# A vision tower with a state-space layer: the gate of y moved to VectorE, the square of the keys to ScalarE, slots and orders planned anew

## The diff under test

GpSimd loses its two wide products outside the scan. ScalarE scales y in place in the score banks `SB` instead of writing it to `y3`, and VectorE then multiplies it by `zs` into `y3`, which frees the banks. ScalarE squares the keys in place. One of the two warming matmuls of an image goes. Most slots, the assignment of the uses to the banks G0 to G2, and the order of the steps within a slot on every engine are new. The diff is cut to the moved work, the slots (some lines of one slot up or down are left out) and the first lines of the orders on GpSimd and TensorE.

```diff
-AT_WARM = (2, 5, 14, 17, 11,)
-WARM = (0, 1, 0, 0, 1,)
+AT_WARM = (17, 7, 8, 16, 7,)
+WARM = (0, 0, 1, 0, 0,)
-AT_XD = -12
-AT_XPROJ = -12
-AT_XPROJ_OUT = -12
-AT_PROJ_STORE = -12
-AT_DT_LOAD = -9
-AT_SOFT = -8
-AT_U = -7
+AT_XD = -17
+AT_XPROJ = -15
+AT_XPROJ_OUT = -13
+AT_PROJ_STORE = -16
+AT_DT_LOAD = -16
+AT_SOFT = -9
+AT_U = -8
-AT_TIMES = 2
+AT_TIMES = 1
-AT_B = (-4, -1, 0, 2,)
-AT_C = (1, 3, 2, 4,)
-AT_Y_OUT = (6, 10, 12, 18,)
+AT_B = (-13, -10, -2, -10,)
+AT_C = (-2, -7, -1, 0,)
+AT_Y_OUT = (6, 10, 12, 17,)
...
 AT_TURN_Y = 22
 AT_YG = 23
-AT_Y3 = 25
-AT_OUT = 26
+AT_Y3 = 23
+AT_OUT = 25
...
-AT_KSQ = 34
-AT_V = 34
+AT_KSQ = 35
+AT_V = 35
...
-AT_GATE_STORE = 70
-AT_GATE_LOAD = 71
+AT_GATE_STORE = 64
+AT_GATE_LOAD = 67
...
-G0_USES = {"v": AT_V, "AV2": AT_AV[2], "qk": AT_QK, "h3T2": AT_H3T2, "values": AT_VALUES, "gate": AT_GATE, "h2T": AT_H2T}
+G0_USES = {"v": AT_V, "AV2": AT_AV[2], "qk": AT_QK, "h3T2": AT_H3T2, "values": AT_VALUES, "h3T": AT_H3T, "patch0": AT_PATCH[0], "AV1": AT_AV[1], "ws": AT_WS}
...
@@ GpSimd, order of a slot: what makes the next input now comes ahead of the product with C
+                        for s, q in at(k + AT_IN):
+                            inputs(s, q, k)
...
                         for s, q in at(k + AT_TIMES):
                             times_c(s, k)
...
-                    for s, q in at(AT_KSQ):
-                        pool.wait_ge(where["k"].drained, where["k"].count("k", s))
-                        tt(ka[:], ka[:], ka[:], ALU.mult).then_inc(ksq_ready, 1)
...
-                    for s, q in at(AT_Y3):
-                        pool.wait_ge(S.drained, S.count("turn_y", s))
-                        pool.wait_ge(S.drained, S.count("z", s))
-                        tt(y3[:], y3[:], zs[:], ALU.mult).then_inc(y3_ready, 1)
@@ TensorE, order of a slot: it now begins with
                     for n in range(UNITS):
                         for s, q in at(AT_TURN_P[n]):
                             turn_probs(s, n)
                     for p in range(PAIRS):
                         for s, q in at(AT_PAIR[p]):
                             expert_pair(s, p)
@@ ScalarE
             def scale_y(s):
                 o = filled("turn_y", s)
-                if s > 0:
-                    filled("out", s - 1)
                 for c in range(IC):
-                    last = go(y3[:, c, :], o[:, c // 2, (c % 2) * T:(c % 2 + 1) * T], ACT.Identity,
-                              scale=lng[:, c:c + 1], bias=lnb[:, c:c + 1])
-                last.then_inc(S.drained, 1)
+                    mine = o[:, c // 2, (c % 2) * T:(c % 2 + 1) * T]
+                    last = go(mine, mine, ACT.Identity, scale=lng[:, c:c + 1], bias=lnb[:, c:c + 1])
+                last.then_inc(y_scaled, 1)
...
+                    for s, q in at(AT_KSQ):
+                        act.wait_ge(where["k"].drained, where["k"].count("k", s))
+                        go(ka[:], ka[:], ACT.Square).then_inc(ksq_ready, 1)
@@ VectorE
+            def gate_y(s):
+
+                dve.wait_ge(y_scaled, s + 1)
+                dve.wait_ge(S.drained, S.count("z", s))
+                if s > 0:
+                    filled("out", s - 1)
+                v.tensor_tensor(y3[:].rearrange("p (a b) t -> p a (b t)", a=2), S.tile,
+                                zs[:].rearrange("p (a b) t -> p a (b t)", a=2), ALU.mult).then_inc(S.drained, 1)
+                dve.wait_ge(S.drained, S.count("turn_y", s))
+                dve.sem_inc(y3_ready, 1)
```

More of the change, by code:

```diff
@@ L53 @@
 SLOPE = 0.2
-AT_WARM = (2, 5, 14, 17, 11,)
-WARM = (0, 1, 0, 0, 1,)
+AT_WARM = (17, 7, 8, 16, 7,)
+WARM = (0, 0, 1, 0, 0,)
 AT_LOAD = -34
-AT_PATCH = (-31, -30, -27,)
+AT_PATCH = (-30, -30, -27,)
 AT_PATCH_OUT = (-29, -29, -26,)
-AT_EMBED = -24
-AT_EMBED_OUT = -23
+AT_EMBED = -26
+AT_EMBED_OUT = -24
 AT_XB = -23
@@ L85 @@
 AT_Y_STATS = 18
-AT_Y_STD = 20
-AT_Y_NORM = 21
+AT_Y_STD = 19
+AT_Y_NORM = 20
 AT_TURN_Y = 22
 AT_YG = 23
-AT_Y3 = 25
-AT_OUT = 26
[L92 to L96, removed]
-AT_MIX = 31
-AT_RK = 32
-AT_RK_OUT = 33
-AT_KSQ = 34
-AT_V = 34
[L102 to L108, removed]
+AT_Y3 = 23
+AT_OUT = 25
+AT_OUT_STATS = 26
+AT_OUT_STD = 27
+AT_OUT_NORM = 27
+AT_H1T = 28
+AT_H1T_OUT = 27
+AT_MIX = 31
+AT_RK = 31
+AT_RK_OUT = 34
+AT_KSQ = 35
+AT_V = 35
+AT_FFN = 36
+AT_FFN_STATS = 36
+AT_FFN_STD = 39
+AT_FFN_NORM = 42
+AT_H2T = 42
+AT_H2T_OUT = 43
+AT_QK = 43
 AT_QK_OUT = 43
-AT_VALUES = 47
-AT_VALUES_OUT = 48
-AT_SCORES = (43, 45, 46, 49,)
+AT_VALUES = 49
+AT_VALUES_OUT = 50
+AT_SCORES = (44, 45, 46, 49,)
 AT_TURN_P = (48, 51, 53, 55,)
[L114 to L119, removed]
-AT_ATT = 60
[L121 to L127, removed]
-AT_TOP2 = 70
-AT_WS = 70
-AT_WS_OUT = 71
-AT_GATE_STORE = 70
-AT_GATE_LOAD = 71
-AT_H3T2 = 75
-AT_SCALE = (75, 75, 76, 77,)
-AT_PAIR = (76, 77, 78, 78,)
+AT_AV = (50, 52, 54, 59,)
+AT_PR = (44, 46, 47, 50,)
+AT_MAX = (47, 47, 50, 52,)
+AT_PROBS = (48, 48, 52, 52,)
+AT_PT = (49, 52, 54, 56,)
+AT_MEET = (51, 54, 55, 59,)
+AT_ATT = 60
+AT_ATT_STD = 61
+AT_ATT_NORM = 62
+AT_H3T = 62
+AT_H3T_OUT = 64
+AT_GATE = 67
+AT_GATE_IN = 68
+AT_GATE_EXP = 69
+AT_TOP2 = 70
+AT_WS = 72
+AT_WS_OUT = 73
+AT_GATE_STORE = 64
+AT_GATE_LOAD = 67
+AT_H3T2 = 76
+AT_SCALE = (75, 76, 76, 78,)
+AT_PAIR = (77, 78, 78, 79,)
 AT_ACC_OUT = 80
 AT_MOE_T = 86
-AT_MOE_STATS = 88
-AT_MOE_STD = 89
-AT_MOE_NORM = 89
+AT_MOE_STATS = 87
+AT_MOE_STD = 88
+AT_MOE_NORM = 87
 AT_STORE = AT_MOE_NORM + 1
@@ L424, in at @@
                         return live(b, par, g, slot)
+                    for s, q in at(AT_GATE_LOAD):
+                        spread_gates(s)
                     for ng in range(GC):
@@ L430, in step @@
                             spread_rows(s, Cb[:, n0:n0 + NG, :], 1 + STATES + n0, NG, C_landed[ng])
[L431 to L437, removed]
+                    for s, q in at(AT_PROJ_STORE):
+                        store_proj(s)
                     for ng in range(GC):
@@ L442, in step @@
                             spread_rows(s, Bb[:, n0:n0 + NG, :], 1 + n0, NG, B_landed[ng])
-                    for s, q in at(AT_PROJ_STORE):
-                        store_proj(s)
+                    for s, q in at(AT_DT_LOAD):
+                        after(sp, dt_ready, s)
+                        spread_rows(s, dtin[:].rearrange("p (o t) -> p o t", o=1), 0, 1, dtin_landed)
                     for s, q in at(AT_STORE):
                         store_out(s)
-                    for s, q in at(AT_GATE_LOAD):
-                        spread_gates(s)
+                    for s, q in at(AT_LOAD):
+                        load(s)
+                    for s, q in at(AT_GATE_STORE):
+                        store_gates(s)
             for dst, src in loads:
@@ L501, in step @@
                     for k in range(GROUPS):
+                        for s, q in at(k + AT_IN):
+                            inputs(s, q, k)
+                    for s, q in at(AT_MOE_STD):
+                        inverse_std(s, "moe")
+                    for s, q in at(AT_OUT_STD):
+                        inverse_std(s, "out")
+                    for s, q in at(AT_U):
+                        make_u(s, q)
+                    for k in range(GROUPS):
                         for s, q in at(k + AT_TIMES):
                             times_c(s, k)
+                    for s, q in at(AT_Y_STD):
+                        inverse_std(s, "y")
                     for s, q in at(AT_ATT_STD):
                         inverse_std(s, "att")
[L506 to L512, removed]
-                    for s, q in at(AT_KSQ):
-                        pool.wait_ge(where["k"].drained, where["k"].count("k", s))
-                        tt(ka[:], ka[:], ka[:], ALU.mult).then_inc(ksq_ready, 1)
                     for s, q in at(AT_FFN_STD):
                         inverse_std(s, "ffn")
[L518 to L521, removed]
-                    for s, q in at(AT_Y3):
-                        pool.wait_ge(S.drained, S.count("turn_y", s))
-                        pool.wait_ge(S.drained, S.count("z", s))
-                        tt(y3[:], y3[:], zs[:], ALU.mult).then_inc(y3_ready, 1)
             nc.gpsimd.memset(h1T[:, :, 0:1], 0.0).then_inc(zeros_ready, 1)
@@ L741, in at @@
                         return live(b, par, g, slot)
[L743 to L781, removed]
                     for n in range(UNITS):
@@ L787, in step @@
                             expert_pair(s, p)
-                    for s, q in at(AT_WARM[3]):
-                        keep_busy(WARM[3])
                     for s, q in at(AT_WARM[2]):
                         keep_busy(WARM[2])
+                    for s, q in at(AT_QK):
+                        queries_keys(s)
+                    for s, q in at(AT_XB):
+                        pe.wait_ge(where["embed"].drained, where["embed"].count("embed", s))
+                        project_in(s, hT[q], "xb", 0)
+                    for s, q in at(AT_RK):
+                        pe.wait_ge(mix_step, 4 * (s + 1))
```

(233 more changed lines are left out.)

6 lines of the change are left out of this document (4 added, 2 removed).

## The program it belongs to

```python
h = patches(x) @ W.T + b                                   # 196 tokens x 256
# 1: state-space layer, 512 inner channels, 16 states, 4 taps
xb, z = split(h @ in_proj.T);  xb = silu(conv4(xb))
dt_in, B, C = split(xb @ x_proj.T);  dt = softplus(dt_in * dt_w + dt_b)
state[t] = exp(dt * A) * state[t-1] + xb * dt * B          # scan over tokens
y = sum_states(state * C) + xb * D_param
y = layernorm(y) * ln_g + ln_b
y = y * silu(z)                                            # the gate of y
h = layernorm(h + y @ out_w.T)
# 2: channel mix
r = sigmoid(xr @ W_r.T);  k = xk @ W_k.T                   # xr, xk: mixes of a token and the one before
h = layernorm(h + r * (square(relu(k)) @ W_v.T))           # the square of the keys
# 3: attention, 8 heads, leaky scores, softmax
h = layernorm(h + gamma * attention(h) + h)
# 4: 8 experts, top 2
h = layernorm(h + sum_e(gate_e * (h @ We_e.T + be_e)))
```

## Baseline

| | |
|---|---|
| median of 3 runs | 4683.52 us (4680.42 to 4685.36) |
| the profiled execution | 4687.52 us, span 4685.5 us |
| TensorE busy (matmul) | 4386.0 us, 94% |
| GpSimd busy | 4332.2 us, 92% |
| VectorE busy | 3726.6 us, 80% |
| ScalarE busy | 3705.0 us, 79% |
| mean granted clock of TensorE | 0.978 |
| the chain that ended last | PE 33%, ACT 29%, DVE 23%, issue 7%, POOL 5% |

### One profiled run, no edit

The page is one execution under the profiler, slowest core; times in us unless marked ns, Lnnn a source line. Parts: engine busy times, 40 slices in busy tenths (PEclk is TensorE's granted clock), DMA queues, the critical chain, the costliest instruction groups (busy, mean ns, idle before and its releaser), DMA issues.

```text
span 4685.5 us, 92000 instructions
## 1 busy us (share of the span) xinstructions
PE 4386.0 (94%) x31744; PEld 3882.0 (83%) x31744; DVE 3726.6 (80%) x7504; ACT 3705.0 (79%) x8898; POOL 4332.2 (92%) x3272
## 2 busy tenths in 40 slices
PE   4689999999999999999999999999999999999998
PEld 3578888888888888888888888888888888888777
DVE  3578888888888888888888888888888888888753
ACT  4688888888888888888888888888888888888752
POOL 4999999999999999999999999999999999999950
PEclk8799999999999999999999999999999999999987
DMA  4223233223223223223323323323322322322200
GB/s 101 64 68 77 61 76 86 58 71 86 60 74 81 62 76 78 67 70 78 72 67 76 75 64 76 84 58 73 86 59 71 85 61 75 80 65 72 68 18 28
DMA packets 730607, 328.77 MB, mean 70 GB/s; under 512 B 631542, under 2 KB 655392, under 8 KB 729888
## 3 DMA queue, kind: packets, MB, share of 16 engines
q1 hardware_dynamic: 730144, 322.89, 27.9%
HBM read 307.88 MB, written 14.90 MB: 69 GB/s over the span
## 4 chain that ended last, share of the span: by engine, by line
PE 33%; ACT 29%; DVE 23%; issue 7%; POOL 5%; DMA 1%; SPq 1%; ACTq 0%; DVEq 0%; POOLq 0%
PE G L719 15%; DVE X L1089 9%; ACT dA L892 8%; PE YB L599 5%; DVE xbs L1066 4%; PE SB L576 4%; PE SB L668 3%; ACT pT L971 3%; PE G L639 3%; POOL X L482 2%; POOL X L472 2%; ACT y L907 2%; ACT xbs L849 2%; ACT dt L880 2%; ACT ysb L926 2%
## 5 line engine op out<-in xcount | busy, mean ns | idle before, releaser
L1089 DVE TENSOR_TENSOR_SCAN X<-dA,X 128x392 f32<-128x392 f32 x2048 | 1873.3, 957 | 370.2 <-ACT dA L892 327.1
L482 POOL TENSOR_TENSOR X<-X,Cb 128x784 f32<-128x784 f32 x1024 | 1896.9, 1852 | 24.9 <-DVE X L1089 24.6
L472 POOL TENSOR_TENSOR X<-u,Bb 128x784 f32<-128x784 f32 x1024 | 1898.9, 1854 | 7.0 <-DMA Bb<-proj_rows 6.8
L892 ACT ACTIVATE dA<-dt,negA 128x195 f32<-128x195 f32 x4096 | 1519.4, 418 | 144.5 <-DVE X L1089 122.0
L599 PE MATMUL YB<-idn,X 128*98 128x128 f32 x8192 | 1074.5, 276 | 40.1 <-POOL X L482 40.0
L599 PEld LDWEIGHTS YB<-idn,X 128*98 128x98 f32 x8192 | 912.1, 129 | 96.1 <-POOL X L482 50.9
L719 PE MATMUL G<-hg,we 128*128 128x196 f32 x4096 | 723.5, 333 | 7.4 <-DVE hg L1205 7.4
L719 PEld LDWEIGHTS G<-hg,we 128*128 128x128 f32 x4096 | 680.5, 192 | 46.5 <-issue 45.0
L576 PE MATMUL SB<-hT,win 128*128 128x196 f32 x2048 | 373.6, 335 | 34.8 <-ACT hT L840 34.4
L691 PEld LDWEIGHTS G<-vs,pT 98*98 98x98 f32 x4096 | 401.4, 172 | 3.8 <-ACT pT L971 2.4
L691 PE MATMUL G<-vs,pT 98*98 98x33 f32 x4096 | 395.7, 252 | 1.9 <-ACT pT L971 1.9
(11 more groups left out here) (145 smaller groups left out, 6621.8 us busy)
## 6 DMA issues: line engine op xcount, KB each, us to landing
Bb<-proj_rows SPq DMA_DIRECT2D x256, 392.0 KB, 4.3
Cb<-proj_rows SPq DMA_DIRECT2D x256, 392.0 KB, 4.9
Gb<-gate_rows SPq DMA_DIRECT2D x64, 784.0 KB, 4.5
px<-in_x SPq DMA_DIRECT2D x1024, 36.8 KB
out<-ob SPq DMA_DIRECT2D x64, 196.0 KB
dtin<-proj_rows SPq DMA_DIRECT2D x64, 98.0 KB, 3.1
we<-in_w_e SPq DMA_DIRECT2D x1, 2048.0 KB
proj_rows<-pj SPq DMA_DIRECT2D x64, 25.3 KB
```

What stands on the lines that cost most here:

```text
L472: tt(X[(GROUPS * s + g) % RING][:], u[q % 2][:, c:c + 1, :].broadcast_to([P, NG, T]), Bb[:, NG * ng:NG * (ng + 1), :], ALU.mult).then_inc( ...
L482: tt(t[:], t[:], Cb[:, n0:n0 + NG, :], ALU.mult).then_inc(prod_ready, 1)
L892: last = go(dA[i % DRING][:, j, 1:T], dt_[q % 2][:, c, 1:T], ACT.Exp, scale=negA[:, c, n:n + 1])
L1089: v.tensor_tensor_scan(t, dA[i % DRING].rearrange("p n t -> p (n t)"), t, 0.0, ALU.mult, ALU.add).then_inc(scan_done, 1)
```

## Timing with the edit

Faster: a run takes 3.1% less time than it did.

The new kernel takes 4539.7 us (median of 4 runs, 4529.74 to 4542.14) against 4684.44 us for the kernel before, run beside it: 145 us less, a ratio of 0.9687 with a 95% interval of 0.9669 to 0.9704. The range of the prediction ended at 4550 us. The profiled execution has a span of 4528.0 us and a mean granted clock of 0.979, where before had 0.978.

The account below looks back on a forecast made before the run. The prediction took TensorE to bound the kernel: 66.8 us of work plus about 1.7 us of gaps make 68.5 us per image, 1.1 us less, about 70 us over 64 images; 4683.5 less 70 is 4613 us, range 4550 to 4690.

Parts of the forecast that it names:

- what goes off GpSimd and what it costs elsewhere: Two products, 1845 and 841 ns per image, leave GpSimd; ScalarE gets about 0.48 us, VectorE about 0.96 us.
- The lower end of GpSimd's own time: GpSimd alone could run an image in about 65.7 to 67 us, most of its wait for ScalarE's keys gone.
- the step that TensorE sets the new pace: TensorE's work of 66.8 us per image plus about 1.7 us of gaps gives 68.5 us, 1.1 us less.
- the third of a microsecond: On TensorE, one warming matmul fewer takes about this much off its 67.1 us of work per image.
- The floor of 4510 us: Kernel time if all of TensorE's gaps went, which the prediction said in-order engines won't reach.
- The way to the other side: Score banks held longer stall TensorE by 2 us or more per image: about 4720 us; chance of slower 0.10.

## Review

### Why the prediction was right in its direction and wrong in its size

**The main cause is the load of GpSimd, in a plan in which nothing else holds the kernel.** In the new plan, with both products put back on GpSimd alone, the kernel took 4703.9 us against 4539.7: moving 171.8 us of GpSimd's work gave 164 us. With one more product on it that nobody waits for, 65.3 us in all, the kernel took 4595.7 us, 56 more. In the four kernels of the new plan that differ in GpSimd's load (both products on it, the product that nobody waits for, the square of the keys alone, none) an image takes GpSimd's work and 2.1 to 2.3 us (67.6 + 2.2, 66.0 + 2.3, 65.9 + 2.2, 65.0 + 2.1). The time measured fits this sum: 69.6 us per image before, 67.1 after, 2.5 us x 64 = 160 us, near the 157.5 us between the two profiled spans (4685.5 and 4528.0 us).

**Right: what goes off GpSimd and what it costs elsewhere.** The prediction took 2.69 us per image off GpSimd, put 0.48 us on ScalarE and 0.96 us on VectorE, and held both below 90% busy. The square took 534 ns, the gate 968 ns, and the two engines came to 864 and 881 of 1000 us. The Trainium skill, page GPSIMD Engine Reference, section Engine selection, advises VectorE for elementwise work, with GpSimd about 2x slower on products of two inputs. Here the same 128x784 product took 1846 ns on GpSimd and 968 ns on VectorE, where one operand comes from PSUM: 1.9 times, so the trace agrees. Nor did the new product slow GpSimd's own: its two products of the scan took 1854 and 1852 ns on average before and 1856 and 1854 ns after, and the longest single one went from 1888 to 1896 ns. The Trainium skill, page SBUF — State Buffer, section Who interferes with whom, says that a VectorE instruction with at most one SBUF input, outside its two-port modes, does not contend with GpSimd. The gate reads one operand from PSUM, and this trace agrees with that. The lower end of GpSimd's own time, 65.7 us per image, was too low: its wait for the keys (78.2 us over the run) did go, but its waits for the loads of B and C rose from 6.8 to 75.4 us, and its idle time stayed at about 2 us per image.

**Wrong: the step that TensorE sets the new pace, with about 1.7 us of gaps per image.** From it came 68.5 us per image and 4613 us. The 1.1 us of gaps too many are 70 us over 64 images, nearly all of the 73 us by which the forecast missed. The prediction had GpSimd alone at 65.7 to 67 us per image, and the kernel came to 67.1. TensorE's busy time was sized well, 66.5 us against a predicted 66.8, but its gaps did not stay at 1.7 us; they shrank from 2.5 to 0.6 us. The prediction gave no reason for 1.7 us, and in the new plan with both products back on GpSimd they are 2.7 us: their size follows from how long GpSimd takes. With a second warming matmul put back, 21.7 us of TensorE's work in all, the kernel took 4539.5 us, no more than without it. So TensorE at 99% busy was not the limit, and the third of a microsecond that the prediction credited to the missing warming matmul was worth nothing that can be told from the spread of the runs. The floor of 4510 us, called out of reach, was missed by only 30 us.

**Missing: that the gain needs the new plan.** The prediction treated the new slots and orders as a source of gaps only. With the products moved and the old slots and orders kept, the kernel took 4749.5 us, 1.4% more than before. GpSimd then had 65.1 us of work in an image of 70.7 us and waited for VectorE in 71 of 1000 us. The chain of before had hinted at it: GpSimd was 5% of it, TensorE 33%, ScalarE 29%, VectorE 23%. The runs read as if two limits had lain side by side near 69.6 us before, GpSimd's load and a loop through the other engines, with the change lifting both; which steps form that loop was not shown. The new plan without the moves gave nothing either: 4703.9 us, 0.46% more than before. Each alone loses, both together give 145 us.

**The way to the other side** was that the score banks stay taken longer until TensorE stalls by 2 us per image and the time is about 4720 us (2 us more on each of 64 images would be 128 us, or 4741 us on top of 4613). In the new plan TensorE's whole idle is 0.6 us per image, and its transposes of probabilities wait for the gate of y in 9.1 us over the run. In the old plan with the products moved the time did come out above before, and this wait was there, with 35.9 us over the run, 0.6 us per image. But TensorE's idle grew by only 0.3 us per image; the rest is slower matmuls (67.9 us busy instead of 67.2), in a run whose granted clock was 0.968 against 0.978, and 0.79 in one 20 us window.

**Open** is which steps of the plan carry it. With one drain moved a slot later, which removed a ScalarE wait of 4.05 us per image, the old plan with the products moved stayed where it was (4745.3 us against 4749.5). With VectorE's old order in the new slots the kernel took 5135.9 us, with its new order in the old slots, the products moved, 5052.6 us, and with ScalarE's new order in them 5428.1 us.

### What to carry to other kernels

When two engines are both above 96% busy, their shares do not tell which one sets the pace: put a small piece of work that nobody waits for on each, and see which one is paid for. Here 21.7 us more on TensorE at 99% cost nothing measurable, and 65.3 us more on GpSimd at 97% cost 56 us. The chain is only a hint: with that extra work on TensorE, 66% of the chain ran through TensorE, and the time was the same. Work taken off a full engine pays only if nothing else holds the kernel at nearly the same pace; here the move alone lost 1.4%, and with a new schedule it gained 3.1%. Here an order of steps was good only for the slots that it was made for.

### What the runs showed that was not expected

- A full GpSimd shows 97% here, not 100%: of the 2.1 us per image that it is idle, 1.2 us are waits for the loads of C and B (11.6 and 6.6 us in the new kernel's stretch of 2000 to 3000 us). The chain of the new kernel leads back from the loads of C to SyncE's line that issues the 16 loads of a later image (`SPq L391`, 8%). Moving those was not tried.
- Exchanging the order of steps on one engine cost 7.9 to 15.9% against before, with the same instructions, and the granted clock fell with it, to 0.92 to 0.95 over the span.
- The longest wait of an engine may hold nothing: a 4.05 us wait of ScalarE in every image was removed, others grew in its place, and the time did not move.
